# An attention kernel: bias rows times wo in four column tiles, bias keys' weights turned by VectorE and transfers

## The chip, the cores and the metric

The kernel runs on one core of a Trainium2 chip. The metric is device time in microseconds (us), the median of several executions; lower is better. A core has TensorE (PE in the profile; its weight loads are listed as PEld), VectorE (DVE), ScalarE (ACT), GpSimd (POOL) and SyncE (SP), which here only issues transfers (DMAs). The engines run their own instruction lists in order and wait for each other by semaphores. Matrix products are written to PSUM, everything else lives in SBUF; both have 128 partitions.

## What is computed

A first layer of channel attention on 64 batches, then two cross-attention layers and an MLP. The change concerns the two cross-attention layers, where each head has one more key and value than the context gives, the bias key:

```python
kh = jnp.concatenate([kh, jnp.broadcast_to(bias_k, (b, 1, H, K))], axis=1)
vh = jnp.concatenate([vh, jnp.broadcast_to(bias_v, (b, 1, H, K))], axis=1)
logits = jnp.einsum('bqhk,bthk->bhqt', qh, kh) / scale
weights = jax.nn.softmax(logits, axis=-1)
ctx = jnp.einsum('bhqt,bthk->bqhk', weights, vh).reshape(b, q_len, H * K)
return ctx @ wo + bo
```

There are 16 heads of width 128, 64 queries and 64 + 1 keys for each of 64 batches, model width 256. The bias key's share of the output is, for each token, the sum over heads of its weight times the head's row `bias_v @ wo`. The kernel forms these rows once per layer and adds them at the end of a block.

## The kernel before

**Stages.** A first stage (to about 190 us) does the channel attention for 32 pairs of batches. A prologue does the first projections. Then come two layers of eight blocks; a block is 512 tokens (eight batches), and it has eight steps (`super_slot`, 128 steps in all, `U` from 0 to 127, `u = U % 8`). Last come the MLP's eight blocks. A step takes some 13.4 us.

**A step on TensorE.** First half of the step's logits into `ps_l`, then the previous step's weights times values into `ps_c` (`values`), second half of the logits, then the projections that `projections(U)` lists (Q, K and V tiles of later steps, into the two banks `ps_pr0` and `ps_pr1` in turn), then the previous step's context times `wo` into `ps_o` (`output`, L1213). After the first step of a block, `finish` (L1223) adds the previous block's bias rows. Products of Q, K, V and `wo` are made of three products of high and low parts.

**A step on the other engines.** VectorE: maximum, subtraction, sum, reciprocal and scaling of the softmax, two block transposes (`pt_sb`, and `s_sb` in place), then the low parts `cx_lo` of the previous step's context (`context_low_of`), then whatever `projections` gives it (`evac`). SyncE's queue carries the four transfers that finish the transpose (`turn_probabilities`), among loads and stores. ScalarE: the high parts `cx_hi`, the exponential, and a copy of each projection out of its bank (`evac`), in the order of the list. A projection may start once the one two places ahead of it in the list has been copied out.

**The bias rows (kind "W").** `lmat` holds, for each head, a 128 x 17 matrix; four products of `lmat` with `w_raw_o` make one group of four heads. There are eight such groups, four for each layer: one in the prologue, the others at the end of the lists of steps 0, 2, 4, 61, 63, 65 and 67 (`BIAS_ROWS`). The four products accumulate in one 17-partition strip of a bank (L1128). VectorE adds the strip to `bw_f` (L851); after a layer's last group it makes high and low parts `bw_sb`.

**The bias keys' weights (kind "B").** In each step VectorE writes the weights of four heads to `pb_sb` (tokens in partitions; its column 16 is one). At the end of a block's last list TensorE turns it by four transposes (L1121) into a bank, ScalarE copies it to `pbt_sb` (L632) and makes a second copy (L634), VectorE makes the low part (L841). `finish`, in the next block's first step, multiplies `pbt_sb` by `bw_sb`.

Of the kernel before, what the change touches and what calls it, by code (L numbers as in the profile page):

```python
# [134 lines left out]
def build(nc, x, ctx, ctx_t, zw, zb, weights, rows, bo, b2, out):  # L135
# [34 lines left out]
    pb_sb, _ = sp.put("pb_sb", [P, PAIRS, H + 1])  # L170
# [78 lines left out]
    turned pt_ld0 pt_ld1 pv_done cxhi_done cxlo_done o_done pbt_done pbt_hi pbt_ev pbt_copied fin_done xout_done  # L249
# [20 lines left out]
    def evac_of(use):  # L270

        kind, idx = use
        return {"Q": S.q_ev, "K": S.k_ev, "V": S.v_ev, "W": S.w_ev, "R": S.prm_ok, "B": S.pbt_ev, "F": S.m_gelu}[kind], idx + 1
# [5 lines left out]
    with nc.Block() as block:  # L279
# [3 lines left out]
        def _(e):  # L283
# [283 lines left out]
        def _(e):  # L567
# [44 lines left out]
            def evac(use):  # L612
# [13 lines left out]
                elif kind == "V":  # L626
                    e.wait_ge(S.v_mm, idx + 1)
                    e.activation(v_sb[:, idx % PAIRS, :], ps_pr[bank][:], ACT.Copy).then_inc(S.v_ev, 1)  # L628
                elif kind == "B":
                    e.wait_ge(S.pbt_done, idx + 1)  # L630
                    ge(e, S.fin_done, idx)
                    e.activation(pbt_sb[0:H + 1, :], ps_pr[bank][0:H + 1, :], ACT.Copy).then_inc(S.pbt_hi, 1)  # L632
                    e.wait_ge(S.pbt_hi, idx + 1)
                    e.activation(pbt_sb[64:64 + H + 1, :], pbt_sb[0:H + 1, :].bitcast(F32), ACT.Copy).then_inc(S.pbt_copied, 1)  # L634
# [59 lines left out]
            def super_slot(U):  # L694
# [9 lines left out]
                for use in uses[1:]:  # L704
                    if use != ("F", 6) and use != ("F", 7):
                        evac(use)
                if u == 5:
# [28 lines left out]
        def _(e):  # L736
# [90 lines left out]
            def evac(use):  # L827
# [11 lines left out]
                elif kind == "B":  # L839
                    e.wait_ge(S.pbt_hi, idx + 1)  # L840
                    e.tensor_tensor(pbt_sb[32:32 + H + 1, :], ps_pr[bank][0:H + 1, :], pbt_sb[0:H + 1, :].bitcast(F32), ALU.subtract).then_inc(S.pbt_ev, 1)  # L841
                elif kind == "F":
                    gelu_low(0, idx)
                elif kind == "W":
# [67 lines left out]

            def super_slot(U):
# [14 lines left out]
                if u == 0:  # L928
                    ge(e, S.pbt_done, g)
# [46 lines left out]
            context_low_of(LAST - 1)  # L976
            for j in (FT - 2, FT - 1):
# [25 lines left out]
        def _(e):  # L1003
# [83 lines left out]
            def project(use):  # L1087
# [30 lines left out]
                elif kind == "B":  # L1118
                    e.wait_ge(S.norm_done, (idx + 1) * STEPS)
                    for p in range(PAIRS):  # L1120
                        ins = e.transpose(ps_pr[bank][0:H + 1, P * p:P * p + P], pb_sb[:, p, :], ident[:])  # L1121
                    ins.then_inc(S.pbt_done, 1)
                elif kind == "W":
# [120 lines left out]
            for use in uses[0:5]:  # L1244
# [3 lines left out]
            for use in uses[5:]:  # L1248
# [69 lines left out]
```

## Time and profile before

| | |
|---|---|
| Median of 3 runs | 2127.78 us (2125.7 to 2128.72) |
| Profiled execution, its own time | 2129.63 us |
| Its span, first to last instruction | 2127.8 us |
| PE busy | 2072.2 us (97% of the span) |
| DVE / ACT / POOL busy | 51% / 50% / 15% of the span |
| PE's share of the chain that ended last | 92% |
| Mean granted TensorE clock | 0.997 |

The page gives busy time by engine and the chain of work that ended last, followed back from the last instruction. A matrix product's busy time overlaps the next one's, since products are pipelined: what one costs in a row of products is read from the distance between starts, not from its length. `128*17` ahead of a shape is the part of the array used (rows and columns), and an f32 product appears as two records, so that `x8` stands for four products.

### The profile page before, as it was taken

What the parts mean: (1) busy time and instruction counts of PE and PEld (TensorE: products, weight loads), DVE (VectorE), ACT (ScalarE), POOL (GpSimd) and SP (SyncE); (2) the same over time, 40 slices, a digit from 0 to 9 for tenths busy, and PEclk for the clock granted to TensorE, in tenths of its full rate; (3) what the DMA queues carried; (4) which work ended last, traced back from release to release, by engine and by line L of the source; (5) the groups of instructions that cost most, each with busy time, mean ns of one, the idle gap of its engine ahead of it and who ended that gap; (6) DMA issues with size and microseconds to landing.
All of it is one profiled execution on the core that took longest, in us unless ns stands there. A gap on an engine that the chain in (4) does not pass through costs nothing.

```text
span 2127.8 us, 61793 instructions
## 1 busy us (share of the span) xinstructions
PE 2072.2 (97%) x27467; PEld 1791.8 (84%) x27467; DVE 1080.2 (51%) x2062; ACT 1055.3 (50%) x1859; POOL 312.9 (15%) x307
## 2 busy tenths in 40 slices
PE   7888999999999999999999999999999999999999
PEld 5666888888888888888888888888888888888888
DVE  5785445454545454544445444445454545465563
ACT  5776554445454544444544444444444444445544
POOL 6893310000000000001320000000000000011110
PEclk9999999999999999999999999999999999999999
DMA  4521111111121211113421111111111111223432
GB/s 150 168 84 62 22 41 41 42 39 44 35 48 32 44 39 41 40 42 101 120 61 41 41 41 41 41 41 42 40 41 41 42 41 41 62 60 89 119 100 70
DMA packets 308467, 123.97 MB, mean 58 GB/s; under 512 B 243788, under 2 KB 293354, under 8 KB 308202
## 3 DMA queue, kind: packets, MB, share of 16 engines
q1 hardware_dynamic: 308202, 120.02, 21.5%
q8 instruction: 217, 3.56, 0.7%
q14 instruction: 48, 0.39, 0.1%
HBM read 73.83 MB, written 29.36 MB: 48 GB/s over the span
## 4 chain that ended last, share of the span: by engine, by line
PE 92%; POOL 3%; ACT 2%; DVE 2%; issue 1%; DMA 0%; SPq 0%; ACTq 0%; POOLq 0%; DVEq 0%
PE ps_pr L1078 54%; PE ps_o L1213 17%; PE ps_l L1181 7%; PE ps_c L1197 6%; PE ps_o L1258 4%; PE ps_l L1037 1%; ACT z_p L573 1%; DVE g_lo L862 1%; PE ps_o L1070 1%; POOL z_xn L495 1%; PE ps_pr L1128 1%; DVE z_nmx L760 1%; ACT z_pt L581 1%; POOL z_sn L496 1%; POOL z_rs L491 0%
## 5 line engine op out<-in xcount | busy, mean ns | idle before, releaser
L917 DVE TENSOR_REDUCE small<-ps_l 128x8 f32<-128x520 f32 x128 | 89.6, 700 | 573.6 <-PE ps_l L1181 573.6
L692 ACT ACTIVATE cx_hi<-ps_c 128x512 fp32r<-128x512 f32 x254 | 137.9, 595 | 406.2 <-PE ps_c L1197 376.1
L1213 PE MATMUL ps_o<-w_hi_o,cx_hi 128*128 128x256 f32 x1016 | 290.7, 286 | 0.0
L1213 PE MATMUL ps_o<-w_lo_o,cx_hi 128*128 128x256 f32 x1016 | 287.6, 283 | 0.0
L1213 PE MATMUL ps_o<-w_hi_o,cx_lo 128*128 128x256 f32 x1016 | 287.3, 283 | 0.0
L624 ACT ACTIVATE k_sb<-ps_pr,prm 128x512 f32<-128x512 f32 x256 | 176.7, 690 | 174.2 <-PE ps_pr L1078 174.2
L1078 PE MATMUL ps_pr<-h_hi,w_hi_q 128*128 128x512 f32 x640 | 257.4, 402 | 3.6 <-ACT g_raw L643 2.7
L620 ACT ACTIVATE q_sb<-ps_pr,prm 128x512 f32<-128x512 f32 x256 | 176.6, 690 | 161.6 <-PE ps_pr L1078 158.5
L1078 PE MATMUL ps_pr<-h_lo,w_hi_q 128*128 128x512 f32 x640 | 249.7, 390 | 0.4 <-issue 0.4
L1078 PE MATMUL ps_pr<-h_hi,w_lo_q 128*128 128x512 f32 x640 | 249.9, 390 | 0.0
L628 ACT ACTIVATE v_sb<-ps_pr 128x512 f32<-128x512 f32 x256 | 153.3, 599 | 175.0 <-PE ps_pr L1078 175.0
L1078 PE MATMUL ps_pr<-w_hi_v,c_hi 128*128 128x512 f32 x512 | 207.0, 404 | 0.0
L1213 PEld LDWEIGHTS ps_o<-w_hi_o,cx_hi 128*128 128x128 f32 x1016 | 194.8, 192 | 11.7 <-DVE x_st L901 5.7
L1078 PE MATMUL ps_pr<-w_hi_v,c_lo 128*128 128x512 f32 x512 | 199.8, 390 | 0.0
L1078 PE MATMUL ps_pr<-c_hi,w_hi_k 128*128 128x512 f32 x512 | 199.5, 390 | 0.0
L1078 PE MATMUL ps_pr<-w_lo_v,c_hi 128*128 128x512 f32 x512 | 199.5, 390 | 0.0
L1078 PE MATMUL ps_pr<-c_hi,w_lo_k 128*128 128x512 f32 x512 | 199.2, 389 | 0.0
L1078 PE MATMUL ps_pr<-c_lo,w_hi_k 128*128 128x512 f32 x512 | 199.2, 389 | 0.0
L1213 PEld LDWEIGHTS ps_o<-w_lo_o,cx_hi 128*128 128x128 f32 x1016 | 194.8, 192 | 3.5
L1213 PEld LDWEIGHTS ps_o<-w_hi_o,cx_lo 128*128 128x128 f32 x1016 | 194.6, 192 | 0.0
L924 DVE TENSOR_REDUCE small<-s_sb 128x8 f32<-128x520 f32 x128 | 89.0, 695 | 172.5 <-ACT s_sb L703 172.5
L1181 PE MATMUL ps_l<-k_sb,q_sb 64*64 64x65 f32 x8192 | 172.2, 221 | 1.3 <-issue 1.2
(155 smaller groups left out, 3827.7 us busy)
## 6 DMA issues: line engine op xcount, KB each, us to landing
x_st<-x_scratch SPq DMA_DIRECT2D x41, 512.0 KB, 3.8
pt_sb<-s_sb SPq DMA_DIRECT2D x512, 32.0 KB, 2.0
x_turned<-x_st SPq DMA_DIRECT2D x68, 128.0 KB
x_t<-x_turned SPq DMA_DIRECT2D x17, 512.0 KB, 3.8
ct_st<-ctx_t SPq DMA_DIRECT2D x16, 512.0 KB, 4.0
x_scratch<-x_st SPq DMA_DIRECT2D x16, 512.0 KB, 3.0
w_raw_q<-weights SPq DMA_DIRECT2D x12, 512.0 KB, 4.8
z_x<-x SPq DMA_DIRECT2D x32, 128.0 KB, 2.2
```

The costliest lines, as they stand in the source:

```text
L495: e.tensor_scalar(z_xn[:], z_x[:, i % ZX, :], z_mv[:, par, 0, 0:1], z_rs[:, par, 0:1], ALU.subtract, ALU.mult).then_inc(S.z_norm_x, 1)
L620: e.activation(q_sb[:, place(idx), :], ps_pr[bank][:], ACT.Identity, bias=parameter(0, layer)[:, head:head + 1]).then_inc(S.q_ev, 1)
L624: e.activation(k_sb[:, idx % HG, :, 0:Q], ps_pr[bank][:].rearrange("p (a c) -> p a c", c=Q), ACT.Identity, bias=parameter(1, layer)[:, hea ...
L628: e.activation(v_sb[:, idx % PAIRS, :], ps_pr[bank][:], ACT.Copy).then_inc(S.v_ev, 1)
L692: e.activation(by_batch(context(U)[0], b), ps_c[b][:].rearrange("p (s q) -> p s q", q=Q), ACT.Copy).then_inc(S.cxhi_done, 1)
L917: e.reduce_max(four(mx), logits, AX.X).then_inc(S.max_done, 1)
L924: e.reduce_sum(sm, s_sb[:], AX.X).then_inc(S.sum_done, 1)
L1078: ins = e.matmul(dst, a, b, start=(n == 0), stop=(n == len(terms) - 1))
L1181: ins = e.matmul(ps_l[64 * b:64 * b + 64, i, KEYS * j:KEYS * j + KEYS], q_sb[rows, place(HG * n + j), t:t + Q], k_sb[rows, j, 2 * (p0 + i) ...
L1197: ins = e.matmul(ps_c[b][64 * c:64 * c + 64, o:o + Q], v_sb[r, p0 + i, k:k + 64], pt_sb[r, HG * i + hh, :], start=True, stop=True, skip_gr ...
L1213: ins = e.matmul(ps_o[ph][:, D * i:D * i + D], a[:, i, P * hh:P * hh + P], b[:, hg, D * hh:D * hh + D], start=(hg == 0 and i == 0 and hh = ...
L1258: ins = e.matmul(ps_o[p // 2][:, D * (p % 2):D * (p % 2) + D], g[:, j, t], w, start=(j == 0 and n == 0), stop=(j == FT - 1 and n == 2))
```

## The change

**The bias rows.** The four products of a group no longer accumulate. Each writes a strip of its own, at partitions 0, 32, 64 and 96 of the bank, with its own 32 columns of the array. VectorE adds the four strips to `bw_f` one after the other, each addition waiting for the one before; the semaphore that frees the bank for a later projection counts all four.

**The bias keys' weights.** Kind "B" is gone from the lists. `pb_sb` is padded to 32 columns per pair. At the end of a block's last step VectorE turns it in blocks of 32 x 32 into `pb_t`, SyncE issues four transfers that bring the blocks to partitions 96 to 127 of `pbt_sb`, and in the next block's first step ScalarE makes the two copies (`bias_high`, behind the fourth V) and VectorE the low part (`bias_low`). After the last block both run behind the last context parts, ahead of the MLP's last two tiles of the first block.

```diff
-    if U % STEPS == STEPS - 1:
-        uses = uses + [("B", U // STEPS)]
...
-    pb_sb, _ = sp.put("pb_sb", [P, PAIRS, H + 1])
+    pb_sb, _ = sp.put("pb_sb", [P, PAIRS, 32])
+    pb_t, _ = sp.put("pb_t", [P, PAIRS, 32])
...
+            def turn_bias(g):
+                e.wait_ge(S.pb_turned, g + 1)
+                ge(e, S.pbt_ev, g)
+                for a in range(P // 32):
+                    e.dma_start(pbt_sb[96:128, :].bitcast(F32).rearrange("p (j a t) -> p j a t", a=P // 32, t=32)[:, :, a],
+                                pb_t[32 * a:32 * a + 32]).then_inc(S.pbt_ld, 16)
...
                 turn_probabilities(U)
+                if U % STEPS == STEPS - 1:
+                    turn_bias(U // STEPS)
...
+            def bias_high(g):
+                e.wait_ge(S.pbt_ld, (g + 1) * (P // 32) * 16)
+                ge(e, S.fin_done, g)
+                source = pbt_sb[96:96 + H + 1, :].bitcast(F32)
+                e.activation(pbt_sb[0:H + 1, :], source, ACT.Copy).then_inc(S.pbt_hi, 1)
+                e.activation(pbt_sb[64:64 + H + 1, :], source, ACT.Copy).then_inc(S.pbt_copied, 1)
...
-                    e.tensor_tensor(bw_f[:], ps_pr[bank][0:H + 1, 0:D], bw_f[:], ALU.add).then_inc(S.w_ev, 1)
+                    for hh in range(HG):
+                        ge(e, S.w_ev, HG * idx + hh)
+                        e.tensor_tensor(bw_f[:], ps_pr[bank][32 * hh:32 * hh + H + 1, 0:D], bw_f[:], ALU.add).then_inc(S.w_ev, 1)
...
+            def bias_low(g):
+                e.wait_ge(S.pbt_hi, g + 1)
+                e.tensor_tensor(pbt_sb[32:32 + H + 1, :], pbt_sb[96:96 + H + 1, :].bitcast(F32), pbt_sb[0:H + 1, :].bitcast(F32),
+                                ALU.subtract).then_inc(S.pbt_ev, 1)
...
+                if u == STEPS - 1:
+                    ge(e, S.pbt_ld, g * (P // 32) * 16)
+                    flat = [t[:].rearrange("p a c -> p (a c)") for t in (pb_t, pb_sb)]
+                    e.transpose(*flat).then_inc(S.pb_turned, 1)
                 if U >= 1:
                     context_low_of(U - 1)
+                if u == 0 and g > 0:
+                    bias_low(g - 1)
...
-                        ins = e.matmul(ps_pr[bank][0:H + 1, 0:D], lmat[:, HG * group + hh, :], w_raw["o"][:, group, D * hh:D * hh + D],
-                                       start=(hh == 0), stop=(hh == HG - 1))
+                        ins = e.matmul(ps_pr[bank][32 * hh:32 * hh + H + 1, 0:D], lmat[:, HG * group + hh, :], w_raw["o"][:, group, D * hh:D * hh + D],
+                                       start=True, stop=True, skip_group_check=True)
```

TensorE before, at the end of the first block's last step: the last K products, the transposes, and the first products of `output`.

```order
L1078 MATMUL ps_pr<-c_hi,w_hi_k 128x512
L1078 MATMUL ps_pr<-c_lo,w_hi_k 128x512
L1078 MATMUL ps_pr<-c_hi,w_lo_k 128x512
L1121 MATMUL ps_pr<-ident,pb_sb 17x128 x4
L1213 MATMUL ps_o<-w_hi_o,cx_hi 128x256
```

The transposes stand between the last projection and `output`. TensorE now, at the same place (lines have shifted: L1099 is the projections', L1230 that of `output`).

```order
L1099 MATMUL ps_pr<-c_hi,w_hi_k 128x512
L1099 MATMUL ps_pr<-c_lo,w_hi_k 128x512
L1099 MATMUL ps_pr<-c_hi,w_lo_k 128x512
L1230 MATMUL ps_o<-w_hi_o,cx_hi 128x256
L1230 MATMUL ps_o<-w_lo_o,cx_hi 128x256
```

`output` follows the last projection at once, and nothing else moved on this engine. ScalarE before, from that step's K copies to the next block's first Q copies.

```order
L624 ACTIVATE k_sb<-ps_pr,prm 128x8x64 x4
L632 ACTIVATE pbt_sb<-ps_pr 17x512
L634 ACTIVATE pbt_sb<-pbt_sb 17x512
L692 ACTIVATE cx_hi<-ps_c 128x8x64 x2
L628 ACTIVATE v_sb<-ps_pr 128x512
L703 ACTIVATE s_sb<-s_sb 128x520
L628 ACTIVATE v_sb<-ps_pr 128x512 x3
L620 ACTIVATE q_sb<-ps_pr,prm 128x512 x2
```

The two copies of the turned weights stand behind the K copies of the block's last step. ScalarE now, over the same stretch.

```order
L634 ACTIVATE k_sb<-ps_pr,prm 128x8x64 x4
L703 ACTIVATE cx_hi<-ps_c 128x8x64 x2
L638 ACTIVATE v_sb<-ps_pr 128x512
L714 ACTIVATE s_sb<-s_sb 128x520
L638 ACTIVATE v_sb<-ps_pr 128x512 x3
L646 ACTIVATE pbt_sb<-pbt_sb 17x512
L647 ACTIVATE pbt_sb<-pbt_sb 17x512
L630 ACTIVATE q_sb<-ps_pr,prm 128x512 x2
```

The copies moved behind the next block's V copies, ahead of its Q copies. VectorE before, in the prologue: the last result of the first stage, two low parts of weights, the group's addition, and the first maximum of step 0.

```order
L772 SCALAR_TENSOR_TENSOR z_o<-ps_o,z_c,z_x 128x256 x2
L825 TENSOR_TENSOR w_lo_k<-w_raw_k,w_hi_k 128x1024
L825 TENSOR_TENSOR w_lo_q<-w_raw_q,w_hi_q 128x1024
L851 TENSOR_TENSOR bw_f<-ps_pr,bw_f 17x256
L917 TENSOR_REDUCE small<-ps_l 128x8
```

One addition follows the low part of `w_q`. VectorE now, at the same place.

```order
L786 SCALAR_TENSOR_TENSOR z_o<-ps_o,z_c,z_x 128x256 x2
L839 TENSOR_TENSOR w_lo_k<-w_raw_k,w_hi_k 128x1024
L839 TENSOR_TENSOR w_lo_q<-w_raw_q,w_hi_q 128x1024
L862 TENSOR_TENSOR bw_f<-ps_pr,bw_f 17x256 x4
L933 TENSOR_REDUCE small<-ps_l 128x8
```

Four additions stand where one stood, in all eight groups; the order around them is as it was.

## Rows read from the trace of the kernel before

**Rows 1.** Busy time, granted clock: us, engines (xinstructions), PEclk, DMA share, GB/s.

```profile
330.00:1900.00 1570.00, 1569.26 (x22062) 1366.38 (x22053) 760.04 (x1434) 727.23 (x1148) 110.87 (x123) 1.00 0.19 47
```

**Rows 2.** Timeline, PE, step without either product: start us, us, engine, line, work.

```profile
298.69 0.39 PE L1078 MATMUL ps_pr<-h_hi,w_lo_q 128*128 128x512 f32 x1
...
299.27 0.28 PE L1213 MATMUL ps_o<-w_hi_o,cx_hi 128*128 128x256 f32 x1
```

**Rows 3.** Timeline, PE, end of the first block's last step.

```profile
311.98 0.39 PE L1078 MATMUL ps_pr<-c_hi,w_lo_k 128*128 128x512 f32 x1
312.20 0.60 PE L1121 MATMUL ps_pr<-ident,pb_sb 128*17 128x128 f32 x4
...
313.00 0.28 PE L1213 MATMUL ps_o<-w_hi_o,cx_hi 128*128 128x256 f32 x1
```

**Rows 4.** Timeline, PE and DVE, step 4 with its group of bias rows.

```profile
267.88 1.25 DVE L911 TENSOR_TENSOR cx_lo<-ps_c,cx_hi 128x512 fp32r<-128x512 f32 x2
...
270.10 0.39 PE L1078 MATMUL ps_pr<-h_hi,w_lo_q 128*128 128x512 f32 x1
...
272.71 0.28 PE L1213 MATMUL ps_o<-w_hi_o,cx_hi 128*128 128x256 f32 x1
```

**Rows 5.** Timeline, PE, first stage: eight f32 products in four tiles of 64x64.

```profile
101.89 1.04 PE L1037 MATMUL ps_l<-z_mm,z_mn 64*64 64x256 f32 x16
102.76 0.62 PE L1070 MATMUL ps_o<-z_pt,z_v 64*64 64x128 f32 x16
```

**Rows 6.** Timeline, PE and DVE, the prologue's group and the two K tiles behind it.

```profile
199.20 1.90 PE L1128 MATMUL ps_pr<-w_raw_o,lmat 128*17 128x256 f32 x8
...
201.04 0.50 PE L1078 MATMUL ps_pr<-c_hi,w_hi_k 128*128 128x512 f32 x1
...
202.18 0.41 DVE L851 TENSOR_TENSOR bw_f<-ps_pr,bw_f 17x256 f32<-17x256 f32 x1
202.30 0.40 PE L1078 MATMUL ps_pr<-c_hi,w_lo_k 128*128 128x512 f32 x1
202.64 0.50 PE L1078 MATMUL ps_pr<-c_hi,w_hi_k 128*128 128x512 f32 x1
```

**Rows 7.** A long wait of PE in the timeline, and the windows' row just behind it.

```profile
1932.20 0.50 PE L1078 MATMUL ps_pr<-h_hi,w_hi_q 128*128 128x512 f32 x1 [2.67 <-ACT g_raw L643]
...
1933.00:1937.00 4.00, 4.00 (x19) 3.35 (x18) 3.97 (x8) 3.48 (x7) 0.00 (x0) 0.57 0.20 33
```

**Rows 8.** Step 0's transfers of `pt_sb` (issue in ns, landing in us), and their reader.

```profile
L315 SPq DMA_DIRECT2D pt_sb<-s_sb x4: 610/612/637, 213.8 to 215.8; - x4
DMA to landing us min/median/max: 2.0/2.0/2.0
...
218.64 1.11 PE L1197 MATMUL ps_c<-pt_sb,v_sb 64*64 64x64 f32 x64
```

**Rows 9.** Timeline, step 63: GpSimd, VectorE and PE.

```profile
1062.43 2.41 POOL L518 TENSOR_TENSOR w_lo_o<-w_raw_o,w_hi_o 128x1024 fp32r<-128x1024 f32 x1
1062.44 2.95 DVE L932 TENSOR_TENSOR s_sb<-s_sb,small 128x512 f32<-128x512 f32 x1
...
1066.65 1.25 DVE L911 TENSOR_TENSOR cx_lo<-ps_c,cx_hi 128x512 fp32r<-128x512 f32 x2
1069.04 0.36 PE L1213 MATMUL ps_o<-w_hi_o,cx_hi 128*128 128x256 f32 x1
```

**Rows 10.** Groups of instructions, VectorE's transpose of 128x256: busy us, mean ns.

```profile
L814 DVE STREAM_TRANSPOSE x_st<-x_st 128x256 f32<-128x256 f32 x4 | 1.7, 435 | 0.0
```

**Rows 11.** Timeline across the first block's end, and ScalarE's second copy (groups).

```profile
309.84 1.25 DVE L911 TENSOR_TENSOR cx_lo<-ps_c,cx_hi 128x512 fp32r<-128x512 f32 x2
323.41 0.60 ACT L628 ACTIVATE v_sb<-ps_pr 128x512 f32<-128x512 f32 x1 [0.76 <-PE ps_pr L1078]
328.80 0.64 PE L1223 MATMUL ps_o<-bw_sb,pbt_sb 81*128 81x256 f32 x4
...
L634 ACT ACTIVATE pbt_sb<-pbt_sb 17x512 fp32r<-17x512 f32 x16 | 10.1, 629 | 0.5
```

More of the change, by code:

```diff
@@ L248, in build @@
     q_mm k_mm v_mm q_ev k_ev v_ev x_raw_ev x_hi_ev x_ev c_hi_ok c_ok bias_col half_done qk_done max_done sub_done exp_done sum_done rec_done norm_done
-    turned pt_ld0 pt_ld1 pv_done cxhi_done cxlo_done o_done pbt_done pbt_hi pbt_ev pbt_copied fin_done xout_done
+    turned pt_ld0 pt_ld1 pv_done cxhi_done cxlo_done o_done pb_turned pbt_ld pbt_hi pbt_ev pbt_copied fin_done xout_done
     m_bld m_xld m_rld m_sto m_st m_mv m_eps m_rs m_xn m_xt m_xt_st m_xt_ld m_xraw m_xhi m_xlo
@@ L272, in evac_of @@
         kind, idx = use
-        return {"Q": S.q_ev, "K": S.k_ev, "V": S.v_ev, "W": S.w_ev, "R": S.prm_ok, "B": S.pbt_ev, "F": S.m_gelu}[kind], idx + 1
+        return {"Q": S.q_ev, "K": S.k_ev, "V": S.v_ev, "W": S.w_ev, "R": S.prm_ok, "F": S.m_gelu}[kind], (idx + 1) * (HG if kind == "W" else 1)
     def ge(engine, sem, value):
@@ L628, in evac @@
                     e.activation(v_sb[:, idx % PAIRS, :], ps_pr[bank][:], ACT.Copy).then_inc(S.v_ev, 1)
[L629 to L634, printed above, removed]
                 elif kind == "F":
                     gelu(0, idx, bank)
+            def bias_high(g):
[4 more added lines that the diff above has]
+                e.activation(pbt_sb[64:64 + H + 1, :], source, ACT.Copy).then_inc(S.pbt_copied, 1)
             def gelu(b, j, bank):
@@ L703, in super_slot @@
                 e.activation(s_sb[:], s_sb[:], ACT.Exp, scale=SCALE).then_inc(S.exp_done, 1)
-                for use in uses[1:]:
+                for n, use in enumerate(uses[1:]):
                     if use != ("F", 6) and use != ("F", 7):
                         evac(use)
+                    if n == 2 and u == 0 and g > 0:
+                        bias_high(g - 1)
                 if u == 5:
@@ L717, in _ @@
                 context_high_of(LAST - 1, b)
+            bias_high(ALL - 1)
             for j in (FT - 2, FT - 1):
@@ L838, in evac @@
                         e.tensor_copy(lmat[:, :, H], parameter(4, idx)).then_inc(S.lmat_ok, 1)
-                elif kind == "B":
-                    e.wait_ge(S.pbt_hi, idx + 1)
-                    e.tensor_tensor(pbt_sb[32:32 + H + 1, :], ps_pr[bank][0:H + 1, :], pbt_sb[0:H + 1, :].bitcast(F32), ALU.subtract).then_inc(S.pbt_ev, 1)
                 elif kind == "F":
@@ L848, in evac @@
                         e.wait_ge(S.bo_ld, layer * 16 + 16)
-                    else:
-                        e.wait_ge(S.w_ev, idx)
-                    e.tensor_tensor(bw_f[:], ps_pr[bank][0:H + 1, 0:D], bw_f[:], ALU.add).then_inc(S.w_ev, 1)
+                    for hh in range(HG):
+                        ge(e, S.w_ev, HG * idx + hh)
+                        e.tensor_tensor(bw_f[:], ps_pr[bank][32 * hh:32 * hh + H + 1, 0:D], bw_f[:], ALU.add).then_inc(S.w_ev, 1)
                     if group == GROUPS - 1:
-                        e.wait_ge(S.w_ev, idx + 1)
+                        e.wait_ge(S.w_ev, HG * (idx + 1))
                         ge(e, S.fin_done, layer * BLOCKS)
@@ L927, in super_slot @@
                 e.wait_ge(S.rec_done, U + 1)
-                if u == 0:
-                    ge(e, S.pbt_done, g)
                 e.tensor_tensor(pb_sb[:, 2 * ph:2 * ph + 2, HG * hg:HG * hg + HG], four(s_sb[:, :, Q]), four(rc), ALU.mult)
@@ L976, in _ @@
             context_low_of(LAST - 1)
+            bias_low(ALL - 1)
             for j in (FT - 2, FT - 1):
@@ L1117, in project @@
                     e.transpose((ps_pr[bank][:, 0:PRM] if idx else ps_o[1][:, 256:256 + PRM]), rows_sb[0:PRM, :], ident[0:PRM, 0:PRM]).then_inc(S.r_mm, 1)
[L1118 to L1122, printed above, removed]
                 elif kind == "W":
@@ L1243, in _ @@
             uses = projections(LAST - 1)
-            for use in uses[0:5]:
+            for use in uses[0:4]:
                 project(use)
@@ L1247, in _ @@
             values(LAST - 1)
-            for use in uses[5:]:
+            for use in uses[4:]:
                 project(use)
```

## The prediction

> **What bounds the kernel now.** I read the busy time by windows first: from 330 to 1900 us TensorE is busy for 1569.3 of 1570 us at a granted clock of 1.00, VectorE for 760 and ScalarE for 727 [rows 1]. So in the sixteen blocks TensorE's own row of products sets the time, and what leaves that row comes off the end, as long as nothing else is late at the new, earlier start. What a step costs there I read from starts, since products overlap: from the last projection's product to the fourth product of `output` it is 0.58 us where nothing stands between [rows 2], 1.02 with the four transposes [rows 3], and 2.61 with a group of bias rows [rows 4]. Then I looked for the places where another engine ends just ahead of TensorE, because a gain stops there: the prologue [rows 6], step 0 [rows 8] and step 63 [rows 9].
>
> **The change, part by part. Transposes off TensorE:** 1.02 - 0.58 = 0.44 us a block. Of the sixteen, the eighth shares its step with bias rows and is counted with them, and the last lies in the handover to the MLP. Fourteen give 14 x 0.44 = 6.2 us.
>
> What takes their place lies on other engines. VectorE's extra transpose of 128x128 is not in the trace; one of 128x256 took 0.435 us [rows 10], so it lies between half of that, 0.22, and 0.44, and I take 0.3. It stands ahead of the low context parts, which end at 309.84 + 1.25 = 311.09 [rows 11] and would end at 311.4. `output`, which needs them, can now start at 312.20, where the transposes started [rows 3]: 0.8 us of cover, so I cost it at nothing. If that cover were gone, 0.3 x 14 = 4 us would come back. SyncE's four transfers take some 0.61 us each to issue [rows 8], 2.4 us, behind the four of `pt_sb`, which leave from about 309.9 on; the last starts at about 314.1 and, with the 2.0 us to landing of their larger neighbours, lands at about 316. Queued behind them is the load of a later block's context, then the next step's `pt_sb`, some ten us later. ScalarE's two copies begin after the fourth V copy, 323.41 + 0.60 = 324.0, and take 2 x 0.63; VectorE's low part runs beside the second one. All is ready at about 325.4, and `finish` asks for it at 328.80 [rows 11]: 3.4 us of cover. The Q copies behind the ScalarE copies move by up to 1.3 us, and their banks are asked for only in the next step. In the last block the two copies stand ahead of two gelus of the MLP; this costs between nothing and 2 x 0.63 = 1.3 us, and I take nothing, because finish and the residual still lie ahead of the use of those gelus. I count no gain there either.
>
> **Bias rows in four tiles:** a group costs 2.61 - 0.58 = 2.03 us now. The trace has no group of four column tiles with 128 rows each. Its nearest row is the first stage's eight f32 products of the same 256 columns in tiles of 64x64: two rounds of four in 102.76 - 101.89 = 0.87 us [rows 5], 0.43 a round. If four run fully side by side there, one product alone takes 0.43, and four in a row 1.73; that fits the 1.84 us from a group's first record to the next product [rows 6] and leaves 0.30 for entering and leaving. The group would then take 0.30 + 0.43 = 0.73, a gain of 1.30 us. The bounds: no gain if the tiles take turns, and 0.87 if two run at a time. I take 1.30, as the row of tiles is the nearest.
>
> The Trainium skill ("TensorE: Matmul & The Clock Gate", section "Measured speedup vs the span model") has 3.07x for four row tiles. By that, one product alone would be 0.87 x 3.07 / 8 = 0.33 us, the fixed part 0.70, the gain 0.90 a group, and the whole sum 9.2 us (estimates). The trace speaks for four: 4 x 0.33 = 1.33 would leave half a us of the 1.84 unexplained.
>
> Where the 1.30 us arrives:
> - Steps 2, 4, 61, 65, 67: in step 4 the low context parts end at 267.88 + 1.25 = 269.1, two us ahead of `output` [rows 4]. All of it arrives: 5 x 1.30 = 6.5 us. The three extra additions on VectorE, some 0.46 us each, start 1.3 us earlier than before and hide behind `output` and the next logits.
> - Step 0 has no `output`. The next user is `values`, at 218.64, and its last transfer was issued at 215.8 and landed 2.0 later, 217.8 [rows 8]. Arrives: 0.8 us.
> - Step 63 has both products. VectorE is late there: one multiplication took 2.95 us, beside a GpSimd subtraction of 2.41 [rows 9]. The low parts end at 1066.65 + 1.25 = 1067.9, with the new transpose 1068.2; `output` started at 1069.04. Arrives: 0.8 us for both products.
> - The prologue goes the other way. The second K tile behind the group needs the bank. The addition started at 202.18, behind other VectorE work that the group does not set, took 0.41, and the tile followed at 202.64 [rows 6]: 0.46 for one link. Four links end at 202.18 + 4 x 0.46 = 204.02, a loss of 1.38 us, and the faster products only make TensorE wait longer: the tile in between ends at 202.70 - 1.30 = 201.40, so it waits 2.6 us. After a wait of 2.67 us the granted clock was 0.57 on average over the next 4 us [rows 7], that is, most of them at the lower of its two levels, 1.2 GHz instead of 2.4; this lost 0.43 x 4 = 1.7 us. I expect the same here: 1.38 + 1.7 = 3.1 us lost.
>
> **The sum:** 6.2 + 6.5 + 0.8 + 0.8 - 3.1 = 11.2 us. The profiled execution took 2129.6 us, its span 2127.8, and the median of the runs is 1.85 us below its time. So 2129.6 - 11.2 = 2118.4 for that execution, and 2127.8 - 11.2 = 2116.6 for the median, which I predict.
>
> The Trainium skill ("VectorE: DVE Perf Modes", section "Rules for kernel authors") speaks against the first part: transpose 128x128 on TensorE if PSUM will do as destination. Followed here, it would take the 6.2 us out of the sum and leave 5.0. The trace decides otherwise, since TensorE is the engine without idle time.
>
> **The rivals.** *A: the column tiles take turns.* Each partition would have to feed four streams of products at once; in rows 5 it feeds two. Against it, those rows already have two column tiles over the same rows of the array. Then the seven groups in the steps gain nothing, step 63 keeps 0.4 of its transposes, and the prologue loses 1.4 without the clock (a wait of 1.3 us). 6.2 + 0.4 - 1.4 = 5.2: 2122.6 us.
>
> *B: the clock stays up in the prologue.* The wait of 2.6 us is an estimate, just short of the one after which it fell. Sum 12.9: 2114.9 us.
>
> *C, slower: the new chain of turned weights ends behind `finish`.* VectorE, SyncE, the transfers, ScalarE and VectorE again now follow each other across two steps, and TensorE, ScalarE's Q copies and VectorE's next maximum all stand behind it in order. TensorE waits from the point at which the transfers land later than 328.8 - 1.4 = 327.4, eleven us later than I expect. A landing at 328.4 costs 1.0 us in each of fifteen blocks: 2116.6 + 15 = 2132 us. Nothing speaks for it: step 0's four transfers all landed in 2.0 us [rows 8].
>
> *D: no change.* A, and VectorE's turn takes 1.25 us or more and uses up its 0.8 of cover and the 0.44 behind it: the transposes give nothing back either, and the prologue's 1.4 stay: 2127 to 2129 us.
>
> **How the numbers follow.** The forecast has 0.62, since its large terms are differences of starts on an engine without waits; A 0.13, B 0.15, C 0.04, D 0.06. The forecast's own range is 2114.5 to 2119.6, the upper end with tiles two at a time (7 x 0.43 = 3.0 us less). The range for 8 in 10 reaches down past B and up to A: 2113.5 to 2122.6. It leaves out C, D and half of A. A measurement can tell some 0.2%, 4.3 us, from no change. Faster by more than that means below 2123.5: the forecast, B and two thirds of A, 0.86. Within it lie D and the rest of A, 0.10. Slower: C, 0.04.
>
> **What would show it.** Right: no transposes on PE; last projection to fourth `output` product at 0.58 us at a block's end and some 1.3 in step 4; four additions in a row from 202.2 in the prologue, the K tile at about 204.0, and a window behind it with a granted clock near 0.5; low context parts ending some 0.8 us ahead of `output` at a block's end; ScalarE's copies of `pbt_sb` starting right behind the fourth V copy, with no wait for the transfers. Wrong: a group of bias rows still 2.0 us long (A); a wait of PE at `output` or `finish` in every block (C, D); a clock that stays at 1.00 near 204 us (B).

## The result, and the profile after

| | before | changed |
|---|---|---|
| Median | 2128.25 us (2125.7 to 2129.61) | 2115.57 us (2113.93 to 2116.93) |
| Profiled span | 2127.8 us | 2115.2 us |
| PE busy | 2072.2 us | 2058.3 us |

The changed kernel is faster: the ratio of its time to that of the kernel before is 0.9941, 95% interval 0.9928 to 0.9953. That is 12.7 us less, where 11.2 had been forecast; 2115.57 lies in the range, 1.0 us below the predicted 2116.6.

TensorE is still the bound. From the windows of the kernel after (us, then busy time and count of PE, PEld, DVE, ACT, POOL, then PEclk, DMA share, GB/s), the row that answers to [rows 1]:

```profile
330.00:1900.00 1570.00, 1567.97 (x22086) 1368.66 (x22084) 774.98 (x1474) 736.14 (x1159) 111.03 (x123) 1.00 0.19 48
```

VectorE is busy for 15 us more of these 1570 us and ScalarE for 9, and TensorE still idles for only 2.

PE's timeline (start us, us, engine, line, operation, tiles) at the end of the first block's last step, to set beside [rows 2, 3], and behind it step 4 with its group of bias rows, beside [rows 4]:

```profile
310.52 0.39 PE L1099 MATMUL ps_pr<-c_hi,w_lo_k 128*128 128x512 f32 x1
310.75 0.28 PE L1230 MATMUL ps_o<-w_hi_o,cx_hi 128*128 128x256 f32 x1
310.86 0.28 PE L1230 MATMUL ps_o<-w_lo_o,cx_hi 128*128 128x256 f32 x1
310.98 0.28 PE L1230 MATMUL ps_o<-w_hi_o,cx_lo 128*128 128x256 f32 x1
311.10 0.28 PE L1230 MATMUL ps_o<-w_hi_o,cx_hi 128*128 128x256 f32 x1
```

```profile
269.92 0.39 PE L1099 MATMUL ps_pr<-h_hi,w_lo_q 128*128 128x512 f32 x1
270.23 0.63 PE L1145 MATMUL ps_pr<-w_raw_o,lmat 128*17 128x256 f32 x8
270.79 0.39 PE L1230 MATMUL ps_o<-w_hi_o,cx_hi 128*128 128x256 f32 x1
...
271.25 0.28 PE L1230 MATMUL ps_o<-w_hi_o,cx_hi 128*128 128x256 f32 x1
```

From the last projection to the fourth product of `output` it is now 311.10 - 310.52 = 0.58 us at the block's end, as in a step that has neither product, and 271.25 - 269.92 = 1.33 in step 4, where it was 2.61. A group costs 1.33 - 0.58 = 0.75 us instead of 2.03.

The prologue went the other way. PE's timeline there (a bracket at the end of a row: idle before it, and what ended that), then VectorE's, then the windows, to set beside [rows 6, 7]:

```profile
198.07 0.62 PE L1145 MATMUL ps_pr<-w_raw_o,lmat 128*17 128x256 f32 x8
198.98 0.50 PE L1099 MATMUL ps_pr<-c_hi,w_hi_k 128*128 128x512 f32 x1 [0.28 <-ACT k_sb L634]
...
200.24 0.39 PE L1099 MATMUL ps_pr<-c_hi,w_lo_k 128*128 128x512 f32 x1
202.87 0.50 PE L1099 MATMUL ps_pr<-c_hi,w_hi_k 128*128 128x512 f32 x1 [2.24 <-DVE bw_f L862]
...
208.30 0.70 PE L1198 MATMUL ps_l<-k_sb,q_sb 64*64 64x65 f32 x32 [0.82 <-issue]
```

```profile
201.05 1.77 DVE L862 TENSOR_TENSOR bw_f<-ps_pr,bw_f 17x256 f32<-17x256 f32 x4
```

```profile
202.00:204.00 2.00, 1.13 (x5) 0.90 (x6) 0.78 (x2) 0.00 (x0) 0.00 (x0) 0.94 1.03 344
204.00:206.00 2.00, 2.00 (x6) 1.63 (x5) 0.00 (x0) 0.69 (x1) 0.00 (x0) 0.50 0.61 234
206.00:208.00 2.00, 1.47 (x4) 0.70 (x3) 0.00 (x0) 0.49 (x1) 0.00 (x0) 0.70 0.00 0
208.00:210.00 2.00, 1.63 (x65) 1.44 (x66) 0.17 (x1) 1.14 (x2) 0.78 (x1) 1.00 0.00 0
```

Four additions take 1.77 us, 0.44 a link. The K tile waits 2.24 us for the last of them, and behind that wait the granted clock is 0.50 from 204 to 206 and 0.70 over the next two: the lower of its two levels, 1.2 GHz, for some 3 us. From the group's first product to that K tile it was 3.44 us before and is 4.80 now; from there to the first logits, 3.82 and 5.43. The loss is 1.36 + 1.61 = 3.0 us. That is this profile; the second part does not come in every execution, as the run of the same kernel below shows.

The turned weights arrive long before they are needed. VectorE's, SyncE's, ScalarE's and PE's timelines around the first block's end, to set beside [rows 11]:

```profile
308.39 0.27 DVE L954 STREAM_TRANSPOSE pb_t<-pb_sb 128x128 f32<-128x128 f32 x1
308.58 1.25 DVE L922 TENSOR_TENSOR cx_lo<-ps_c,cx_hi 128x512 fp32r<-128x512 f32 x2
```

```profile
308.49 2.55 SPq L315 DMA_DIRECT2D pt_sb<-s_sb  x4
311.08 2.54 SPq L322 DMA_DIRECT2D pbt_sb<-pb_t  x4
```

```profile
321.51 0.60 ACT L638 ACTIVATE v_sb<-ps_pr 128x512 f32<-128x512 f32 x1 [0.76 <-PE ps_pr L1099]
322.14 0.63 ACT L646 ACTIVATE pbt_sb<-pbt_sb 17x512 fp32r<-17x512 f32 x1
322.79 0.63 ACT L647 ACTIVATE pbt_sb<-pbt_sb 17x512 fp32r<-17x512 f32 x1
```

```profile
322.87 0.68 DVE L926 TENSOR_TENSOR pbt_sb<-pbt_sb 17x512 fp32r<-17x512 f32 x1
```

```profile
326.91 0.64 PE L1240 MATMUL ps_o<-bw_sb,pbt_sb 81*128 81x256 f32 x4
```

The turn takes 0.27 us. It ends at 308.7, but SyncE is busy with the four issues of `pt_sb` until 311.04, so a later turn would not make the transfers later until then. They are issued by 313.62 and land 1.8 us after their issue, ScalarE's copies start right behind the fourth V copy with no wait, and VectorE's low part ends at 323.55, 3.4 us ahead of `finish`.

In step 0 and in step 63 the gain is cut short by what is late next. PE's timeline of `values` in step 0 and of `output` in step 63, to set beside [rows 8, 9]:

```profile
219.68 1.16 PE L1214 MATMUL ps_c<-pt_sb,v_sb 64*64 64x64 f32 x64 [0.34 <-DMA pt_sb<-s_sb]
```

```profile
1062.47 0.39 PE L1230 MATMUL ps_o<-w_hi_o,cx_hi 128*128 128x256 f32 x1 [0.66 <-DVE cx_lo L922]
```

**Where the 12.6 us of the two spans went**, read step by step from the starts of `output` in the two traces:

| place | forecast | measured |
|---|---|---|
| 14 block ends without transposes | 6.2 | 14 x 0.44 = 6.1 |
| five steps with a group | 6.5 | 5 x 1.28 = 6.4 |
| step 0 | 0.8 | 0.8 |
| step 63 | 0.8 | 0.8 |
| last block's end | 0 | 0.4 |
| prologue | -3.1 | -3.0 |
| sum | 11.2 | 11.5 |

The rest of the 12.6, about 1.1 us, lies for the most part ahead of all that the change touches: the first projection started at 188.21 us in the profile before and at 187.03 in this one. In the ten other profiles below it started between 186.3 and 187.9. With a single profile of the kernel before I can't tell chance from a cause there. Behind it, single waits of up to 0.8 us at a few steps and 0.4 us in the MLP nearly cancel. The waits in steps 58, 82 and 122 come and go from profile to profile. Three differences go with the turned weights: in all ten profiles that have them, steps 37 and 69 are 0.2 and 0.6 us shorter than in the two that don't, and step 125 holds a wait of 0.55 to 1.1 us that the profile puts down to no other engine. Why is open.

### The profile page after: what moved, and what is told of

The parts are those of the page before. It is cut to its first block, busy times and chain, and to the rows that moved or that the text cites. A ratio compares the mean times of both kernels' runs of the same rounds, so it can differ in the third digit from the quotient of the medians.

```text
span 2115.2 us, 61753 instructions
## 1 busy us (share of the span) xinstructions
PE 2058.3 (97%) x27403; PEld 1785.0 (84%) x27403; DVE 1095.4 (52%) x2102; ACT 1056.5 (50%) x1859; POOL 312.1 (15%) x307
## 4 chain that ended last, share of the span: by engine, by line
PE 91%; POOL 3%; ACT 2%; DVE 2%; issue 1%; DMA 0%; SPq 0%; ACTq 0%; POOLq 0%; DVEq 0%
PE ps_pr L1099 53%; PE ps_o L1230 18%; PE ps_l L1198 7%; PE ps_c L1214 6%; PE ps_o L1275 4%; PE ps_l L1058 1%; ACT z_p L583 1%; DVE g_lo L873 1%; PE ps_o L1091 1%; POOL z_xn L505 1%; DVE z_nmx L774 1%; ACT z_pt L591 1%; POOL z_sn L506 1%; POOL z_rs L501 0%; PE ps_o L1240 0%
## 5 line engine op out<-in xcount | busy, mean ns | idle before, releaser
L1230 PE MATMUL ps_o<-w_hi_o,cx_hi 128*128 128x256 f32 x1016 | 289.6, 285 | 0.7 <-DVE cx_lo L922 0.7
L1230 PE MATMUL ps_o<-w_lo_o,cx_hi 128*128 128x256 f32 x1016 | 287.6, 283 | 0.0
L1230 PE MATMUL ps_o<-w_hi_o,cx_lo 128*128 128x256 f32 x1016 | 287.1, 283 | 0.0
L1099 PE MATMUL ps_pr<-h_hi,w_hi_q 128*128 128x512 f32 x640 | 257.6, 402 | 3.3 <-ACT g_raw L654 2.7
L1099 PE MATMUL ps_pr<-h_hi,w_lo_q 128*128 128x512 f32 x640 | 250.1, 391 | 0.0
L1099 PE MATMUL ps_pr<-h_lo,w_hi_q 128*128 128x512 f32 x640 | 249.8, 390 | 0.0
L1099 PE MATMUL ps_pr<-w_hi_v,c_hi 128*128 128x512 f32 x512 | 207.0, 404 | 0.0
L1230 PEld LDWEIGHTS ps_o<-w_hi_o,cx_hi 128*128 128x128 f32 x1016 | 194.6, 192 | 13.6 <-DVE x_st L912 5.6
L1099 PE MATMUL ps_pr<-c_hi,w_hi_k 128*128 128x512 f32 x512 | 200.2, 391 | 2.5 <-DVE bw_f L862 2.2
L1099 PE MATMUL ps_pr<-c_lo,w_hi_k 128*128 128x512 f32 x512 | 199.9, 390 | 0.0
L1099 PE MATMUL ps_pr<-w_hi_v,c_lo 128*128 128x512 f32 x512 | 199.8, 390 | 0.0
L1099 PE MATMUL ps_pr<-c_hi,w_lo_k 128*128 128x512 f32 x512 | 199.8, 390 | 0.0
L1099 PE MATMUL ps_pr<-w_lo_v,c_hi 128*128 128x512 f32 x512 | 199.4, 390 | 0.0
L1230 PEld LDWEIGHTS ps_o<-w_lo_o,cx_hi 128*128 128x128 f32 x1016 | 194.7, 192 | 4.0
L1230 PEld LDWEIGHTS ps_o<-w_hi_o,cx_lo 128*128 128x128 f32 x1016 | 194.7, 192 | 0.0
```

What stands on the lines that cost most here:

```text
L1099: ins = e.matmul(dst, a, b, start=(n == 0), stop=(n == len(terms) - 1))
L1230: ins = e.matmul(ps_o[ph][:, D * i:D * i + D], a[:, i, P * hh:P * hh + P], b[:, hg, D * hh:D * hh + D], start=(hg == 0 and i == 0 and hh = ...
```

## Experiments: each half alone

**Only the bias rows in four tiles**, the bias keys' weights still turned by TensorE. Against the kernel before:

```diff
-                    e.tensor_tensor(bw_f[:], ps_pr[bank][0:H + 1, 0:D], bw_f[:], ALU.add).then_inc(S.w_ev, 1)
+                    for hh in range(HG):
+                        ge(e, S.w_ev, HG * idx + hh)
+                        e.tensor_tensor(bw_f[:], ps_pr[bank][32 * hh:32 * hh + H + 1, 0:D], bw_f[:], ALU.add).then_inc(S.w_ev, 1)
...
-                        ins = e.matmul(ps_pr[bank][0:H + 1, 0:D], ...
-                                       start=(hh == 0), stop=(hh == HG - 1))
+                        ins = e.matmul(ps_pr[bank][32 * hh:32 * hh + H + 1, 0:D], ...
+                                       start=True, stop=True, skip_group_check=True)
```

> Only the bias rows change (four tiles, four additions); the turned weights stay on TensorE. Sum of terms: a group is 1.28 us shorter in five steps (6.4), step 0 gives 0.8, step 63 about 1.1 (there VectorE's low parts are the limit), the prologue loses 1.4 by three more additions and 1.6 by the lower clock behind the wait: 5.3 us faster than before, about 2122.9. If the four tiles took turns, the groups would give nothing and the prologue would lose 1.4: about 2129.6.

Measured: 2121.79 us against 2127.88, ratio 0.9973 (0.9962 to 0.9983), so 6.1 us less. In its trace each of the five steps is 1.28 us shorter, step 0 0.74, step 63 0.98, and the prologue 2.97 longer, with this wait and this clock behind it (PE's timeline, then the window from 204 us):

```profile
203.33 0.49 PE L1078 MATMUL ps_pr<-c_hi,w_hi_k 128*128 128x512 f32 x1 [2.23 <-DVE bw_f L851]
```

```profile
204.00:206.00 2.00, 2.00 (x6) 1.63 (x5) 0.00 (x0) 0.08 (x1) 0.00 (x0) 0.50 0.88 331
```

These places add up to some 5.1 us less, near the 5.3 that was expected; the other 1.0 of the medians lies elsewhere. The prologue's loss belongs to the tiles and their four additions, not to the turned weights.

**Only the turned weights**, the four products accumulating in one strip as before. Against the changed kernel:

```diff
-                    for hh in range(HG):
-                        ge(e, S.w_ev, HG * idx + hh)
-                        e.tensor_tensor(bw_f[:], ps_pr[bank][32 * hh:32 * hh + H + 1, 0:D], bw_f[:], ALU.add).then_inc(S.w_ev, 1)
+                    else:
+                        e.wait_ge(S.w_ev, idx)
+                    e.tensor_tensor(bw_f[:], ps_pr[bank][0:H + 1, 0:D], bw_f[:], ALU.add).then_inc(S.w_ev, 1)
...
-                        ins = e.matmul(ps_pr[bank][32 * hh:32 * hh + H + 1, 0:D], ...
-                                       start=True, stop=True, skip_group_check=True)
+                        ins = e.matmul(ps_pr[bank][0:H + 1, 0:D], ...
+                                       start=(hh == 0), stop=(hh == HG - 1))
```

> Only the bias keys' weights change (VectorE's turn and four transfers); the bias rows accumulate in one strip as before. Sum of terms: 14 blocks at 0.44, 0.35 in step 63, some 0.3 in the last block: 6.8 us faster than before, about 2121.4, with the prologue as before (clock at 1.00). If the gain of the whole change came from the bias rows alone, this would be at 2128. If both parts are independent, the gains of this and of the bias rows alone add up to that of the change, 12.7, save some 0.5 us in step 63, where both meet the same limit.

Measured: 2121.47 us, ratio 0.997 (0.9959 to 0.9982), 6.4 us less. The prologue is as it was: 7.25 us from the group's first product to the logits, and 7.26 in the kernel before. Its group still takes the old time (PE's timeline, step 4):

```profile
268.88 0.39 PE L1099 MATMUL ps_pr<-h_hi,w_lo_q 128*128 128x512 f32 x1
269.20 1.90 PE L1145 MATMUL ps_pr<-w_raw_o,lmat 128*17 128x256 f32 x8
271.03 0.39 PE L1230 MATMUL ps_o<-w_hi_o,cx_hi 128*128 128x256 f32 x1
```

The two halves add up: 6.1 + 6.4 = 12.5 us, and the whole change gave 12.7, with intervals of some 2 us either way on each. In step 63 they do not, as expected: alone they give 0.98 and 0.37 us there, together 0.8, where `output` waits for the low context parts.

## Experiment: two strips instead of four

Products 0 and 2 accumulate in one strip, 1 and 3 in another, and VectorE adds two strips.

```diff
-                    for hh in range(HG):
+                    for hh in range(2):
...
+                        r = 32 * (hh % 2)
-                        ins = e.matmul(ps_pr[bank][32 * hh:32 * hh + H + 1, 0:D], ...
-                                       start=True, stop=True, skip_group_check=True)
+                        ins = e.matmul(ps_pr[bank][r:r + H + 1, 0:D], ...
+                                       start=(hh < 2), stop=(hh >= 2), skip_group_check=True)
```

> The changed kernel with two strips instead of four: two pairs of products, each pair accumulating in its own 32 columns, and two additions. If tiles run fully side by side, two rounds take 0.86 us, a group costs 0.30 + 0.86 = 1.17 instead of 0.75 (last projection to fourth product of output 1.75 us), five steps lose 2.1, and the prologue gains 0.9 for two additions fewer: about 1.2 us slower than the changed kernel, or 0.4 faster if the shorter wait of 1.5 us also keeps the clock up. If three of four products' time were saved by something other than tiles, a group would stay near 0.75. If two tiles take turns it is 2.0.

Measured: 2116.47 us, ratio 0.9946 (0.9934 to 0.9959). PE's timeline in step 4, and in the prologue the K tile behind the additions and the window from 202 us:

```profile
267.09 0.39 PE L1099 MATMUL ps_pr<-h_hi,w_lo_q 128*128 128x512 f32 x1
267.41 1.04 PE L1146 MATMUL ps_pr<-w_raw_o,lmat 128*17 128x256 f32 x8
268.39 0.39 PE L1231 MATMUL ps_o<-w_hi_o,cx_hi 128*128 128x256 f32 x1
...
268.85 0.28 PE L1231 MATMUL ps_o<-w_hi_o,cx_hi 128*128 128x256 f32 x1
```

```profile
201.22 0.50 PE L1099 MATMUL ps_pr<-c_hi,w_hi_k 128*128 128x512 f32 x1 [1.24 <-DVE bw_f L862]
```

```profile
202.00:204.00 2.00, 2.00 (x10) 1.50 (x8) 0.00 (x0) 0.69 (x1) 0.00 (x0) 1.00 1.07 392
```

From the last projection to the fourth product of `output` it is 268.85 - 267.09 = 1.76 us. So one, two and four rounds in a row give 1.33, 1.76 and 2.61: 0.43 for each round, and a fixed part of 1.33 - 0.58 - 0.43 = 0.32. Four column tiles run side by side at the cost of one. That it is the tiles, and not the end of accumulation, is seen in [rows 5]: there the two products of one tile don't accumulate either and still take a round each.

In the prologue the K tile waits only 1.24 us, the granted clock stays at 1.00, and from the group to the logits it is 7.71 us instead of 10.23 in the changed kernel's profile: 0.92 up to the K tile, from the two additions that are left out, and 1.60 behind it, from the clock. I first read this as the fall of the clock going with the length of the wait; the run of the changed kernel in the next section takes that reading away. What two strips win there, 0.9 to 2.5 us, they lose again in the steps, 5 x 0.43 = 2.1; in time the two versions cannot be told apart.

## Experiments: the prologue's group last

```diff
-PROLOGUE = [("Q", n) for n in range(HG)] + [("K", 0), ("W", 0), ("K", 1), ("K", 2), ("K", 3)]
+PROLOGUE = [("Q", n) for n in range(HG)] + [("K", 0), ("K", 1), ("K", 2), ("K", 3), ("W", 0)]
```

No K tile then stands behind the group, and the bank is next asked for by step 0's projections, behind the logits.

> The changed kernel with the prologue's group of bias rows behind the last K tile instead of behind the first. If the prologue's loss is the chain of four additions and the clock behind it, the wait of 2.2 us and the lower clock (1.6) go, and the group hides in the wait for the last K copy ahead of step 0's logits: 5.0 us faster than the changed kernel, about 2110.5, clock 1.00 throughout the prologue. If the clock falls for another reason, only the chain's part goes: about 3.4 us faster. If the prologue's loss is made up later, nothing changes.

Measured: 2112.31 us, ratio 0.9928 (0.9915 to 0.994). From the first K product to the logits it takes 6.60 us; in the changed kernel it took 11.82. PE's and VectorE's timelines behind the K tiles, and the window over them:

```profile
203.04 0.63 PE L1145 MATMUL ps_pr<-w_raw_o,lmat 128*17 128x256 f32 x8
203.94 1.47 PE L1198 MATMUL ps_l<-k_sb,q_sb 64*64 64x65 f32 x64 [0.27 <-issue]
```

```profile
203.74 1.77 DVE L862 TENSOR_TENSOR bw_f<-ps_pr,bw_f 17x256 f32<-17x256 f32 x4 [1.75 <-PE ps_pr L1145]
```

```profile
202.00:204.00 2.00, 1.73 (x17) 0.79 (x17) 0.26 (x1) 1.31 (x3) 0.00 (x0) 1.00 0.93 327
```

The same four additions take the same 1.77 us, but nothing waits for them: the logits start beside them and no half clock follows. That is 5.2 us in this stretch against the profile with the low clock, more than the change had lost there, because the K tiles no longer wait for the group's bank at all. Between the medians it is 3.3 us.

The same with VectorE's turn moved behind the low context parts:

```diff
-                if u == STEPS - 1:
-                    ge(e, S.pbt_ld, g * (P // 32) * 16)
-                    flat = [t[:].rearrange("p a c -> p (a c)") for t in (pb_t, pb_sb)]
-                    e.transpose(*flat).then_inc(S.pb_turned, 1)
                 if U >= 1:
                     context_low_of(U - 1)
                 if u == 0 and g > 0:
                     bias_low(g - 1)
+                if u == STEPS - 1:
+                    ge(e, S.pbt_ld, g * (P // 32) * 16)
+                    flat = [t[:].rearrange("p a c -> p (a c)") for t in (pb_t, pb_sb)]
+                    e.transpose(*flat).then_inc(S.pb_turned, 1)
```

It was run twice, the second time beside the version with the group last alone; the changed kernel was run again beside the first.

> The changed kernel once more, beside the two below on the same chip: 12.3 us faster than before, 2115 to 2116.5.

Measured: 2116.78 us, ratio 0.9946 (0.9933 to 0.9958), against 2128.2 for the kernel before. Its profile holds a surprise in the prologue (PE's timeline, then the window from 204 us):

```profile
202.86 0.50 PE L1099 MATMUL ps_pr<-c_hi,w_hi_k 128*128 128x512 f32 x1 [2.23 <-DVE bw_f L862]
```

```profile
204.00:206.00 2.00, 1.90 (x9) 1.21 (x7) 0.00 (x0) 0.76 (x2) 0.00 (x0) 1.00 0.61 233
```

The K tile waits as long as in the first profile, 2.23 us and 2.24, and the clock stays at 1.00: from the group to the logits it is 8.66 us, not 10.23. Of the five profiles with this wait (the changed kernel twice, the tiles alone, and the two kernels of the next section) the low clock followed in two and not in three. So the three additional links cost their 1.4 us in each of the five, and the clock another 1.6 in two. What decides between them stays open here. Against this profile the group last saves 10.23 - 8.66 = 1.6 us less, 3.6.

> The group of the prologue behind the last K tile, and VectorE's turn of the bias keys' weights behind the low context parts instead of ahead of them. If the low parts limit output in step 63 and in the last block as the trace of the changed kernel shows (0.05 us between them), each gains 0.27: 0.5 us faster than with the group moved alone, about 2111.8, and 3.8 to 5.5 faster than the changed kernel. In the other blocks nothing changes, since the low parts ended 0.92 us ahead. If the transfers' later start (1.3 us) mattered, finish would wait and each block lose: 2113 or more.

Measured: 2111.02 us, ratio 0.9918 (0.9905 to 0.9932).

> The version with the first group of the bias rows behind K3 and the turn behind the low context, run again beside the others: 2111 (5.8 us under the changed kernel in the call before). The late turn alone should be worth some 0.4 us in step 63 and nothing at the other block ends.

> Only the first group of the bias rows moved behind K3, in the same call as the version that also turns later: 2112. If the late turn does no more than its 0.4 us in step 63, the two cannot be told apart by time.

Measured: 2110.76 us, ratio 0.9918 (0.9904 to 0.9932), with both, and 2112.33 us, ratio 0.9925 (0.9912 to 0.9937), with the group last alone. The version with both is the fastest of this study, in its first run 5.8 us under the changed kernel that was run beside it. Of this the late turn's own part is small. In its trace the low context parts end 1.11 us ahead of `output` at the block ends instead of 0.92, which costs nothing either way, and `output`'s wait in step 63 falls from 0.66 to 0.47:

```profile
1057.21 0.39 PE L1230 MATMUL ps_o<-w_hi_o,cx_hi 128*128 128x256 f32 x1 [0.47 <-DVE cx_lo L922]
```

The two medians differ by 1.3 and 1.6 us in the two pairs (of which only the second was run side by side), and their intervals overlap. The traces show 0.2 us in step 63 and, in the second pair, 0.5 at the last block's end; in the first pair the clock was low for longer there in the version with both, which hides it. Whether the rest is the late turn's stays open.

## Experiments: how much VectorE time is covered

Four more turns ahead of the one that is used, each waiting for the one before it; then two.

```diff
+                    for n in range(4):
+                        e.transpose(*flat).then_inc(S.pb_again, 1)
+                        e.wait_ge(S.pb_again, 4 * g + n + 1)
                     e.transpose(*flat).then_inc(S.pb_turned, 1)
```

> The changed kernel with VectorE's turn of a block's weights done five times (four more of 0.30 us each with its wait, 1.2 us). If 0.92 us of cover ahead of output is right, output waits 0.28 us in each of 14 blocks, 1.2 us in step 63 and up to 1.2 in the last block: 3.9 + 2.4 = 6.3 us slower than the changed kernel, about 2122, with a wait for the low context parts in every block. If the turn is hidden however long it takes, the time stays; if it has no cover, 16 x 1.2 = 19 us are lost.

> Two added turns of the bias keys' weights ahead of the one that is used, each waiting for the one before. With four added the low context started 1.39 us later (0.35 each) and output lost 0.62 us at each of 14 block ends, where the low context had ended 0.92 us ahead of it (0.05 is the least seen). If that gap is a cover, 0.70 us lies inside 0.87 and costs nothing at the 14 block ends, nothing net in step 63 (where four turns cost 0.5 net) and some 0.4 us in step 127 (gap 0.31): about 2117, 0.5 over the changed kernel. If VectorE's added time costs in proportion, half of what four turns cost: 0.3 us at each block end and about 2122.6.

Measured: with four more 2128.36 us, ratio 1.0003 (0.9994 to 1.0012), 11.6 us over the changed kernel and all of the gain gone; with two more 2116.78 us, ratio 0.9948 (0.9936 to 0.9961), the time of the changed kernel's second run, though on another chip and with runs from 2115.0 to 2120.5. From the traces (the gap is from the end of `cx_lo` to the start of `output`):

| turns | gap at a block's end | loss there | `output`'s wait in step 63 |
|---|---|---|---|
| 1 | 0.92 us | 0 | 0.66 us |
| 3 | 0.22 us | 0 | 1.36 us |
| 5 | 0.05 us (0.15 in each layer's first block) | 0.62 us | 2.05 us |

VectorE's and PE's timelines at the first block's end with five turns:

```profile
306.73 1.31 DVE L955 STREAM_TRANSPOSE pb_t<-pb_sb 128x128 f32<-128x128 f32 x4
308.07 0.31 DVE L957 STREAM_TRANSPOSE pb_t<-pb_sb 128x128 f32<-128x128 f32 x1
308.31 1.25 DVE L922 TENSOR_TENSOR cx_lo<-ps_c,cx_hi 128x512 fp32r<-128x512 f32 x2
```

```profile
308.86 0.39 PE L1102 MATMUL ps_pr<-c_hi,w_lo_k 128*128 128x512 f32 x1
309.70 0.36 PE L1233 MATMUL ps_o<-w_hi_o,cx_hi 128*128 128x256 f32 x1 [0.45 <-DVE cx_lo L922]
```

And step 63, where the gap is closed already with one turn: PE's timeline with five turns, then with three.

```profile
1066.24 0.39 PE L1233 MATMUL ps_o<-w_hi_o,cx_hi 128*128 128x256 f32 x1 [2.05 <-DVE cx_lo L922]
```

```profile
1062.04 0.39 PE L1233 MATMUL ps_o<-w_hi_o,cx_hi 128*128 128x256 f32 x1 [1.36 <-DVE cx_lo L922]
```

A gap is a cover in the full sense: 0.70 us of added VectorE time cost nothing at 14 block ends, and 1.39 us cost the 0.52 beyond the 0.87 that were free, plus 0.1 for starting the row of products again. Where the gap is zero each turn costs its 0.35 us in full (step 63: 0.66, 1.36, 2.05). The five turns add up to 14 x 0.62 + 1.39 + 1.02 (the last block's end) = 11.1 us, near the 11.6 of the medians. My expectation for them, 6.3, had step 63 and the last block nearly right, at 1.2 each, and the loss at a block's end too low, 0.28 instead of 0.62: an added turn took 0.35 us with its wait and not 0.30, 0.05 of the gap can't be used, and the restart had been left out. For three turns I had expected nothing net in step 63; there the two added turns cost 0.70 us, and only the traces show it.

## Why the prediction was right, step by step

- **Transposes off TensorE.** The forecast was 0.44 us a block; it came in each of fourteen. That start distances and not busy times were read made it exact: by its busy time [rows 3] a block's transposes would have been 0.60. The last block, counted at nothing, gave 0.4: TensorE is the bound there too, and the moved copies delayed nothing that was late.
- **VectorE's turn** was bounded by 0.22 and 0.44 and taken at 0.3; it took 0.27. The cover of 0.8 us came out as a gap of 0.92, of which 0.87 can be used, and the runs with three and five turns show that it is one.
- **The transfers and `finish`.** The cover of 3.4 us ahead of `finish` came out at 326.91 - 323.55 = 3.4. The transfers wait for SyncE, not for the turn, and ScalarE comes to them some 7 us after they land, so nothing came of rival C.
- **Bias rows in four tiles.** Forecast 0.30 fixed and 0.43 a round, a group at 0.73; measured 0.32, 0.43 and 0.75. This was the step with the weakest row behind it, the first stage's tiles of 64x64 [rows 5], and rival A was its price. The runs with two strips and with four decide it: each round costs the same 0.43 us however many of the four tiles it holds, so the tiles don't take turns.
- **Where it is stopped.** Step 0 waited 0.34 us for the transfers of `pt_sb` and step 63 waited 0.66 for `cx_lo`; both gave the 0.8 us that the row of the next late thing allowed [rows 8, 9], not the 1.30 and 1.74 that left TensorE there.
- **The prologue.** Forecast 1.38 for three more links and 1.7 for the clock. The links measured 1.36 in every profile with this wait. The wait was 2.24 us and not 2.6: the tile in between came only 0.9 us earlier instead of 1.30, since it waited 0.28 for ScalarE's copy of the first K tile. The clock's part measured 1.6 where it came, but it came in two profiles of five with the same wait: here the forecast and rival B were both right, each for a part of the executions. The step that failed is the one that took a single row, the wait of [rows 7], as the rule for every wait of that length. Even behind that wait, the same 2.67 us in all twelve profiles, the clock stayed up in two. The medians of the two runs, 2115.57 and 2116.78, lie around the forecast's 2116.6 and above B's 2114.9, and can't say how often it comes.
- **The sum** of these was 11.5 against 11.2 with the low clock, and would be 13.1 without it. The medians moved by 12.7 and, in the second run, by 11.4, between or beside the two; a finer reading they don't allow. That the median came within 1.0 us of the forecast is in part luck: in the profile, 1.1 us of the gain has nothing to do with the change's terms.

The Trainium skill ("TensorE: Matmul & The Clock Gate", section "Measured speedup vs the span model") would have put a group at 1.13 us and the sum at 9.2 by its 3.07x for four row tiles (estimates); the trace of this kernel shows 0.75 and 11.5, a full factor of four in what is not fixed.

The Trainium skill ("VectorE: DVE Perf Modes", section "Rules for kernel authors") sends a transpose of 128x128 to TensorE where PSUM will do. The run with the turned weights alone shows the other side: 6.4 us gained by taking it off an engine with no idle time.

## What to carry to other kernels

Read a step's price on a saturated engine from the distance between starts, and before counting the gain look at each place for the thing that is late next: here it cut what two of the eight groups gave to 0.8 us, and turned one into a loss. Products with few output columns that only share an accumulator can go side by side in column tiles, but their sum moves to another engine as a chain, and such a chain belongs where the buffer's next user comes late: moving one group by three places took off another 3.3 us. Work put on VectorE, which is not the bound here, was free up to the gap ahead of its reader and cost its full length from there.

## What the runs showed that I had not expected

- The same kernel with the same wait of TensorE, 2.24 and 2.23 us at the same place, ran at half clock for some 3 us behind it in one execution and at full clock in the other; over all kernels with this wait it was two profiles with the low clock against three without. A wait of 1.24 us (two strips, one profile) was not followed by it. One profile is not enough to say what a wait does to the clock.
- The wait of 2.67 us near the end [rows 7] stands in all twelve profiles, and what the clock does behind it differs. In ten it is low; in the profile with two strips it was low for longer and cost 1.9 us more than in the changed kernel's. In two, the tiles alone and the three turns, it stays at 1.00. PE's timeline and the window behind the wait, with the tiles alone:

```profile
1925.75 0.50 PE L1078 MATMUL ps_pr<-h_hi,w_hi_q 128*128 128x512 f32 x1 [2.67 <-ACT g_raw L643]
```

```profile
1926.00:1930.00 4.00, 3.81 (x26) 3.15 (x26) 4.00 (x8) 3.89 (x7) 0.00 (x0) 1.00 0.15 25
```

- SyncE took a median of 0.60 us to issue a transfer of 16 KB and the transfer landed 1.8 us after it, against 0.61 and 2.0 for the 32 KB of `pt_sb`: half the bytes saved 0.01 us of the issue and 0.2 of the landing.
- An addition of 17x256 took 0.42 us and a link of the chain with its wait 0.44, so waiting for one's own result cost almost nothing on VectorE here.
